# A graph convolution and routed feed-forward kernel: set-up transposes by unit-matrix products, moved weight loads, and a shorter main list

## The diff under test

The short transposes of the set-up (neighbouring block ends, run ends, carries, tile starts), which went through memory, are done by products with the unit matrix. The record store, the splits of the convolution weights and the bias come in another order. The two feed-forward weight matrices are loaded and split inside the first convolution, near its beginning and its end. The main table has 47 turns in place of 50, six oversize steps in place of five, and the rest list is worked off in pairs of turns; the last turn no longer prepares a next one.

```diff
-    MAIN_OCTS = -(-KSEL // (R * OCT))
-    MAIN = MAIN_OCTS * OCT
+    MAIN_TURNS = -(-KSEL // (R * TN)) - 3
+    MAIN = MAIN_TURNS * TN
+    MAIN_OCTS = -(-MAIN // OCT)
+    REST_PAIR = (MAIN_TURNS - 3) // 2
+    assert MAIN_TURNS % 2 == 1 and REST_PAIR == MAIN_OCTS - 2
     REST_OCTS = -(-(KSEL // NC + 1) * (NC - MAIN) // (R * OCT))
-    OVER_OCTS = 5
+    OVER_OCTS = 6
...
-        ident, ones = sb("ident", [P, P]), sb("ones", [P, P])
+        ident_w, ones = sb("ident", [P, P + 2]), sb("ones", [P, P])
+        ident = ident_w[:, 1:P + 1]
...
-            sp.wait_ge(q["cleared"], 2)
-            sp.dma_start(near_i[1:R, 0:1], dst_blk[0:R - 1, EB - 1:EB]).then_inc(q["near_in"], 16)
-            sp.dma_start(near_i[0:R - 1, 1:2], dst_blk[1:R, 0:1]).then_inc(q["near_in"], 16)
-            sp.dma_start(blk_last_i[:, :], dst_blk[:, EB - 1:EB].rearrange("p a -> a p")).then_inc(q["near_in"], 16)
-
-            sp.wait_ge(q["ends"], 1)
-            sp.dma_start(ends_dram.rearrange("c p -> p c"), run_end[:, :]).then_inc(q["dram_out"], 16)
-            sp.wait_ge(q["dram_out"], 16)
-            sp.dma_start(run_row[:, :, :], ends_dram[None, :, :]).then_inc(q["ends_in"], 16)
-            sp.wait_ge(q["carries"], 1)
-            sp.dma_start(carry_dram[None, :, :], carry_row[:, :, :]).then_inc(q["dram_out"], 16)
-            sp.wait_ge(q["dram_out"], 32)
-            sp.dma_start(carry_in[:, :], carry_dram.rearrange("c p -> p c")).then_inc(q["carry_ld"], 16)
-
-            sp.wait_ge(q["tables"], 1)
-            sp.dma_start(rec[0:E, :].rearrange("(p j) w -> p j w", p=R), stat[:, :, :]).then_inc(q["rec_out"], 16)
+            sp.wait_ge(q["rest_set"], 1)
             sp.dma_start(rec[E:E + EC, :], pad_rec[:, :]).then_inc(q["rec_out"], 16)
-
-            sp.wait_ge(q["cleared"], 1)
             sp.dma_start(rest_dram.rearrange("(p a) w -> p (a w)", p=R),
                          no_row[:, 0:2 * (REST_OCTS + 1) * OCT]).then_inc(q["rest_out"], 16)
-            sp.wait_ge(q["tables"], 2)
-            sp.dma_start(lo_dram.rearrange("(p k) -> p k", k=TN), lo_i[:, :]).then_inc(q["dram_out"], 16)
-            sp.wait_ge(q["dram_out"], 48)
-            sp.dma_start(lo_row[:, :], lo_dram[None, :]).then_inc(q["lo_in"], 16)
+            sp.wait_ge(q["rec_done"], 1)
+            sp.dma_start(rec[0:E, :].rearrange("(p j) w -> p j w", p=R), stat[:, :, :]).then_inc(q["rec_out"], 16)
+
             sp.wait_ge(q["rest_out"], 16)
             sp.wait_ge(q["rec_out"], 32)
-            sp.wait_ge(q["lo_in"], 16)
+            sp.wait_ge(q["lo_row"], 1)
...
-            octs = sp.value_load(oct_n[0:1, 0:1], min_val=MAIN_OCTS + 1, max_val=MAIN_OCTS + REST_OCTS)
+            pairs = sp.value_load(oct_n[0:1, 0:1], min_val=REST_PAIR + 1, max_val=REST_PAIR + REST_OCTS)
             overs = sp.value_load(over_n[0:1, 0:1], min_val=1, max_val=OVER_MAX)
...
+            sp.wait_ge(c["tab8"], MAIN_OCTS)
+            with sp.Fori(MAIN_OCTS, pairs + (MAIN_OCTS - REST_PAIR)) as m:
                 for w, tab in enumerate((n_tab, q_tab)):
                     rows = rest_dram.rearrange("(m c p) w -> m p c w", c=OCT, p=R)[ds(m - MAIN_OCTS, 1), :, :, w]
-                    sp.dma_start(tab[:, ds(OCT * m, OCT)], rows.rearrange("m p c -> (m p) c").bitcast(u32)).then_inc(c["rest_in"], 16)
...
-            last = MAIN_OCTS - 2
-            fetch_selected(2 * last + 3, 1, MAIN_OCTS)
-            store_selected(2 * last, 0)
-            fetch_selected(2 * last + 4, 0, 1, False, True)
-            store_selected(2 * last + 1, 1)
-            with pool.Fori(MAIN_OCTS, octs) as i:
-                fetch_selected(2 * i + 1, 1, i + (1 - MAIN_OCTS), False, True)
-                store_selected(2 * i - 2, 0)
-                fetch_selected(2 * i + 2, 0, i + (2 - MAIN_OCTS), False, True)
-                store_selected(2 * i - 1, 1)
+
+            with pool.Fori(REST_PAIR, pairs) as i:
+                fetch_selected(2 * i + 3, 1, i + (1 - REST_PAIR), False, True)
+                store_selected(2 * i, 0)
+                fetch_selected(2 * i + 4, 0, i + (1 - REST_PAIR), False, True)
+                store_selected(2 * i + 1, 1)
+            for n in range(3):
+                store_selected(2 * pairs + n, n % 2)
             for s in range(2):
-                store_selected(2 * last_oct + s, s)
-            for s in range(2):
-                pool.wait_ge(c[f"sc{s}"], 16 * TN * octs)
+                pool.wait_ge(c[f"sc{s}"], 16 * TN * (pairs + (2 - s)))
...
-            v.tensor_copy(dst_f, dst_i)
-            dve.wait_ge(q["near_in"], 48)
-            v.tensor_copy(blk_last[:, :], blk_last_i[:, :]).then_inc(q["blk_last_ok"], 1)
-            after(v.tensor_copy(near[:, :], near_i[:, :]), st)
+            after(v.tensor_copy(dst_f, dst_i), st)
+            dve.wait_ge(q["pool_const"], 2)
+            v.tensor_scalar(blk_diag[:, :], ident[0:R, 0:R], dst_f[:, EB - 1:EB], None, ALU.mult)
+            after(v.tensor_scalar(blk_ends[:, :], dst_f[:, 0:EB:EB - 1], 1.0, None, ALU.add), q["blk_last_ok"])
             v.tensor_tensor(goes_on[:, 1:EB], dst_f[:, 1:EB], dst_f[:, 0:EB - 1], ALU.is_equal)
+            v.tensor_tensor(wgb[0][:, 1:EB], dst_f[:, 0:EB - 1], dst_f[:, 1:EB], ALU.is_le)
+            dve.wait_ge(q["turned"], 1)
+            after(v.tensor_scalar(near[:, :], banks[1][0:R, 0:2], -1.0, None, ALU.add), st)
             v.tensor_tensor(goes_on[:, 0:1], dst_f[:, 0:1], near[:, 0:1], ALU.is_equal)
...
-            dve.wait_ge(q["blk_all"], 1)
+            dve.wait_ge(q["turned"], 2)
             for k in range(TN):
                 v.tensor_scalar(wgb[k][:, 0:R], banks[0][0:R, 0:R], thr[:, k:k + 1], 0.0, ALU.is_lt, ALU.add,
                                 accum_out=blk_f[:, k:k + 1])
             after(v.memset(carry_row[:, :, :], 0.0), st)
             after(v.tensor_copy(blk_u[:, :], blk_f[:, :]), q["blk_idx"])
-            weight_low(0)
-
-            dve.wait_ge(q["ends_in"], 16)
+
+            dve.wait_ge(q["turned"], 3)
+            v.tensor_copy(run_row[:, 4, :], banks[3][0:1, 0:R])
+            after(v.tensor_copy(run_row[:, 0:4, :].rearrange("a n p -> a (n p)"), banks[2][0:1, 0:4 * R]), st)
             v.tensor_tensor_scan(scan_row[:, 0, :], run_row[:, 1, :], run_row[:, 0, :], 0.0, ALU.mult, ALU.add)
             after(v.tensor_tensor_scan(scan_row[:, 1, ::-1], run_row[:, 3, ::-1], run_row[:, 2, ::-1], 0.0,
                                        ALU.mult, ALU.add), st)
             v.tensor_copy(carry_row[:, 0, 1:R], scan_row[:, 0, 0:R - 1])
             after(v.tensor_copy(carry_row[:, 1, 0:R - 1], scan_row[:, 1, 1:R]), q["carries"])
+            dve.wait_ge(q["turned"], 4)
+            after(v.tensor_copy(carry_in[:, :], banks[4][0:R, 0:2]), st)
+            v.tensor_tensor_scan(from_start, before, one, carry_in[:, 0:1], ALU.mult, ALU.add)
+            after(v.tensor_tensor_scan(to_end[:, ::-1], behind[:, ::-1], one, carry_in[:, 1:2], ALU.mult, ALU.add), st)
+
+            after(v.scalar_tensor_tensor(deg, from_start, -1.0, to_end, ALU.add, ALU.add), st)
+            v.reciprocal(stat[:, :, 2], deg)
+            v.tensor_copy(stat[:, :, 1], dst_f)
+            v.memset(stat[:, :, 3], 0.0)
+            dve.wait_ge(q["src_in"], 16)
+            after(v.tensor_copy(stat[:, :, 0].bitcast(i32), src_i), q["rec_done"])
...
-            for n in range(1, len(convs)):
+            for n in range(len(convs)):
                 weight_low(n)
-            dve.wait_ge(q["carry_ld"], 16)
-            v.tensor_tensor_scan(from_start, before, one, carry_in[:, 0:1], ALU.mult, ALU.add)
-            after(v.tensor_tensor_scan(to_end[:, ::-1], behind[:, ::-1], one, carry_in[:, 1:2], ALU.mult, ALU.add), st)
-
-            after(v.scalar_tensor_tensor(deg, from_start, -1.0, to_end, ALU.add, ALU.add), st)
-            v.reciprocal(stat[:, :, 2], deg)
-            v.tensor_copy(stat[:, :, 1], dst_f)
-            v.memset(stat[:, :, 3], 0.0)
-            dve.wait_ge(q["src_in"], 16)
-            after(v.tensor_copy(stat[:, :, 0].bitcast(i32), src_i), q["tables"])
-
             dve.wait_ge(q["row_in"], 16 * TN)
             for k in range(TN):
                 v.tensor_scalar(wgb[k], wg[k].bitcast(i32), thr[:, k:k + 1], 0.0, ALU.is_lt, ALU.add,
                                 accum_out=blk_cnt[:, k:k + 1])
             after(v.tensor_copy(lane_cnt[:, :], ones[0:R, 0:1]), st)
-            after(v.scalar_tensor_tensor(lo_f[:, :], blk_f[:, :], float(EB), blk_cnt[:, :], ALU.mult, ALU.add), st)
-            after(v.tensor_copy(lo_i[:, :], lo_f[:, :]), q["tables"])
-            weight_low(len(convs))
-
-            dve.wait_ge(q["lo_in"], 16)
+            after(v.scalar_tensor_tensor(lo_f[:, :], blk_f[:, :], float(EB), blk_cnt[:, :], ALU.mult, ALU.add), q["lo_done"])
+
+            dve.wait_ge(q["turned"], 5)
+            by_tile = "a (p k) -> a k p"
+            after(v.tensor_copy(lo_row[:, :].rearrange(by_tile, k=TN),
```

(162 more changed lines are left out.)

20 lines of the change are left out of this document (1 added, 19 removed).

## What the kernel has to compute

```python
def sage_conv(x, src, tgt, W_l, b, W_r):
    summed = segment_sum(x[src], tgt, num_segments=N)
    count = segment_sum(ones, tgt, num_segments=N)
    return (summed / maximum(count, 1.0)[:, None]) @ W_l + b + x @ W_r

def reference(x, ...):
    h = relu(sage_conv(layernorm(x), src, dst, W1_l, b1, W1_r))
    x = x + sage_conv(h, src, dst, W2_l, b2, W2_r)
    z = layernorm(x)
    weights = z @ wr + br
    idx = top_k(weights, 25000)[:24999]
    y = gelu(z[idx] @ w1 + fb1) @ w2 + fb2         # 256 -> 1024 -> 256
    return x + z + zeros.at[idx].set(y * weights[idx][:, None])
```

## Baseline

| quantity | value |
|---|---|
| time of the profiled execution | 3249.62 us |
| its span in the trace | 3247.9 us |
| TensorE busy | 3030.4 us (93%) |
| VectorE busy | 2546.9 us (78%) |
| ScalarE busy | 1715.5 us (53%) |
| GpSimd busy | 2084.3 us (64%) |
| TensorE busy from 80 to 100 us, granted clock | 11.62 of 20 us, 0.74 |
| TensorE busy from 100 to 160 us, granted clock | 60.00 of 60 us, 1.00 |
| gelu instructions, at eight for a turn | 416 |
| feed-forward products, first layer | 3 x 832 |

### Its profile

How to read it: one execution, slowest core, us unless ns; L and a number is a source line. 1 busy time by engine, 2 the same in 40 slices (tenths; PEclk the granted TensorE clock), 3 DMA queues, 4 the chain that set the end, 5 groups by cost and what they waited for, 6 DMA issues and landing times.

```text
span 3247.9 us, 77739 instructions
## 1 busy us (share of the span) xinstructions
PE 3030.4 (93%) x23566; PEld 2924.7 (90%) x23567; DVE 2546.9 (78%) x8136; ACT 1715.5 (53%) x3532; POOL 2084.3 (64%) x2361
## 2 busy tenths in 40 slices
PE   1899999999988999999999952999999999999998
PEld 0899999999988999999999951999999899999997
DVE  5888888888857999999999976777776677676765
ACT  1888888888875666666666630222222222222322
POOL 3666666666626655665666612778887787787774
PEclk9999999999999999999999975999999999999999
DMA  4677777777747888888888840121221222222110
GB/s 116 178 191 195 196 191 192 195 195 190 195 131 207 239 235 236 237 240 239 236 235 239 238 121 11 40 47 39 41 49 40 43 48 51 49 45 48 44 38 15
DMA packets 471240, 447.75 MB, mean 138 GB/s; under 512 B 171777, under 2 KB 426246, under 8 KB 471185
## 3 DMA queue, kind: packets, MB, share of 16 engines
q1 hardware_dynamic: 342721, 259.26, 28.4%
q0 software_dynamic: 126064, 184.75, 23.6%
q10 hardware_dynamic: 2400, 3.15, 0.3%
HBM read 318.02 MB, written 130.78 MB: 138 GB/s over the span
## 4 chain that ended last, share of the span: by engine, by line
PE 77%; POOL 9%; issue 7%; DVE 4%; DMA 2%; ACT 0%; SPq 0%; POOLq 0%; DVEq 0%; ACTq 0%
PE ps L1304 15%; PE ps L1302 15%; PE ps L1303 15%; PE ps L1316 14%; PE ps L1309 6%; POOL sb_X L389 3%; PE ps L1459 3%; PE ps L1458 3%; PE ps L1460 3%; POOL sb_SG L389 2%; POOL result L469 2%; PE ps L1324 2%; POOL rest_rows L476 1%; DVE sb_G L951 1%; DVE sb_U L1044 0%
## 5 line engine op out<-in xcount | busy, mean ns | idle before, releaser
L673 DVE TENSOR_TENSOR sb_U<-ps,sb_U 128x500 fp32r<-128x500 f32 x800 | 502.3, 669 | 212.6 <-ACT sb_U L1117 211.7
L389 POOL DMA_INDIRECT sb_G<-in_x,sb_idx x500 | 522.9, 1046 | 175.3 <-issue 175.3
L389 POOL DMA_INDIRECT sb_G<-hidden,sb_idx x500 | 519.2, 1038 | 176.2 <-issue 176.2
L1117 ACT ACTIVATE sb_U<-ps 128x500 fp32r<-128x500 f32 x800 | 437.7, 587 | 281.4 <-PE ps L1316 209.4
L1316 PE MATMUL ps<-sb_S,sb_G 128*128 128x100 f32 x4000 | 481.4, 276 | 33.0 <-ACT sb_G L1136 24.8
L1269 ACT ACTIVATE sb_GL<-ps,sb_fb_col 128x500 f32<-128x500 f32 x416 | 282.2, 678 | 431.6 <-PE ps L1460 403.7
L1316 PEld LDWEIGHTS ps<-sb_S,sb_G 128*128 128x128 f32 x4000 | 468.8, 194 | 34.2 <-issue 17.7
L1302 PE MATMUL ps<-sb_f_hi,sb_U 128*125 128x256 f32 x1664 | 471.4, 283 | 1.4 <-DVE sb_U L1046 1.2
L1303 PE MATMUL ps<-sb_f_lo,sb_U 128*125 128x256 f32 x1664 | 467.4, 281 | 0.0
L1304 PE MATMUL ps<-sb_f_hi,sb_U 128*125 128x256 f32 x1664 | 466.7, 280 | 0.0
L1262 ACT ACTIVATE sb_CTH<-ps 128x500 fp32r<-128x500 f32 x106 | 56.6, 586 | 543.8 <-PE ps L1309 543.8
(11 more groups left out here) (278 smaller groups left out, 8591.7 us busy)
## 6 DMA issues: line engine op xcount, KB each, us to landing
sb_X<-in_x SPq DMA_DIRECT2D x200, 448.0 KB
hidden<-sb_O SPq DMA_DIRECT2D x100, 448.0 KB
sb_X<-hidden SPq DMA_DIRECT2D x100, 448.0 KB
result<-sb_O SPq DMA_DIRECT2D x100, 448.0 KB
sb_X<-in_x SPq DMA_DIRECT2D x200, 52.0 KB
sb_edge_tab<-edge_records SPq DMA_DIRECT2D x500, 2.0 KB
sb_G<-in_x,sb_idx POOLq DMA_INDIRECT x500
sb_G<-hidden,sb_idx POOLq DMA_INDIRECT x500
```

What stands on the lines that cost most here:

```text
L389: gp.indirect_dma_start(out=out_t[:, j], out_offset=None, in_=table, in_offset=bass.IndirectOffsetOnAxis(ap=offsets[:, j:j + 1], axis=0), ...
L673: v.tensor_tensor(lo[:, s, d, :], banks[bank][:, 0:GN], hi[:, s, d, :].bitcast(fp32), ALU.subtract).then_inc(e["lo"], 1)
L1117: s_.activation((XTH if own else ATH)[:, s, d, :], banks[bank][:, 0:GN], ACT.Copy).then_inc(e["hi"], 1)
```

## Timing with the edit

The edit saved 1.3% of the run time.

| | before | after |
|---|---|---|
| median (lowest to highest), us | 3253.25 (3251.59 to 3255.27), 4 runs | 3211.39 (3211.33 to 3212.70), 4 runs |
| profiled execution / its span, us | 3249.62 / 3247.9 | 3211.33 / 3209.6 |
| TensorE busy | 3030.4 us (93%) | 3014.7 us (94%) |
| GpSimd busy | 2084.3 us (64%) | 2064.9 us (64%) |
| gelu instructions | 416 | 408 |

The ratio is 0.9872, 95% interval 0.9855 to 0.9889. One run more of the kernel before than at the head of the document stands in its median here.

A forecast was written before the change was run, and what follows sets the result against it. TensorE was taken to bound convolution groups from 100 us and feed-forward turns, a serial transfer chain the time before; 3252.8 - 21 - 23 - 1 + 4 = 3211.8, say 3212 us, between 3203 and 3220.

The forecast's parts named there:

- Set-up: Start of the first convolution: products replace four transfer waits, 25.1 us in all, at 1 us each; gain of 21 us.
- four waits for transfers: Set-up chain: block ends 7.57 us, run ends out 6.83 and back 2.62 us, tile starts out 8.12 us.
- counted at nothing: Set-up: carries and tile starts' way back given no gain, since record store, row lookups and VectorE's chain follow closely.
- The guess that it had waited: Set-up: the tile starts' 8.12 us way out probably held waiting behind the 781 KB record store, which now starts earlier.
- Weights inside the convolution: First convolution: two weight splits move from idle set-up time into TensorE-limited groups; 4 us of new stalls allowed.
- Feed-forward: Feed-forward part: 51 turns in all, one less, saves 23.0 us; last turn without transposes for missing rows saves about 1 us.
- slow case: Turn 47 waits 15 us for the longer list and four groups stall 10 us each: about 3263 us; slower 0.01.

## Looking back

### Why the prediction was right

The main cause of the 41.9 us by which the kernel became faster is a sum of two parts. The set-up's serial chain became 18.4 us shorter (first record load issued at 36.9 instead of 55.4 us), and since TensorE is busy all the time from the second group on (869 of the 869 us from 76 to the end of the first convolution), none of the lead is lost up to the feed-forward part, where it is 20.6 us. One feed-forward turn less is worth 23.0 us and a last turn without preparation 0.9 us, of which a longer list took some 6 us back. Done alone, the feed-forward part made the kernel 18.3 us faster; with the set-up part on top of it the last scatter came another 21.0 us earlier.

- **Set-up, forecast 21 us, measured 18.4.** The forecast took four waits for transfers away, 25.1 us, and put 1 us of products in place of each. The products cost more: 3.2 us for the run ends (12.57 to 15.79) and 3.0 us for the tile starts, since five and four fp32 products, seen as ten and eight records, go one after the other and copies from PSUM to one partition follow. So the block ends gave 4.9 us, where 6.6 were forecast (the chain now begins with the load of the edges, which lands at 5.83 us), and the run ends 6.3 where 7.5 were. The tile starts gave 7.0 us, nearly the 7.1 that were forecast, but only because their way back of 1.9 us, counted at nothing, went too. What lies between run ends and tile starts (carries, record store, VectorE's own chain), also counted at nothing, gave 0.2 us.
- **Which products count.** With the run ends alone sent through memory again the trip took 6.89 + 2.36 us and the span grew by 6.1 us: this wait was the price of the trip, and taking it away is worth all that the products don't cost. With the tile starts alone sent through memory again the way out took 1.41 us where it had taken 8.12 us, the first record load was issued only 1.1 us later, and the first convolution ended within 0.2 us of the full change. That transfer had mostly waited for other traffic: in the kernel before, the 781 KB record store was issued 2.8 us ahead of it, a 109 KB store 2.1 us ahead and a 1 MB weight load 2.3 us behind (which of them held it was not separated). The guess that it had waited was right, but the gain was booked on the products; it belongs to the order, in which the store starts at 25.0 us, the tile starts are ready at 31.6 us and no weight load is near.
- **Weights inside the convolution, forecast to cost 4 us: no cost that can be told from scatter.** The two VectorE splits still last 2.26 and 2.28 us, but from the second group to the end of the first convolution the runs with the weights there take 872.9 to 874.1 us and those with the weights in the set-up 873.1 to 873.7. Nor did the forecast see that the move is needed. It took both splits out of "idle set-up time", but in the kernel before one of them had held a gather for 2.40 instead of 1.0 us. With the loads and splits put back into the shortened set-up the first convolution ended 5.2 us later: a 1 MB load overlapped the second group's record loads (5.04 us to landing), a split held GpSimd for 2.3 us, and a later gather took 2.4 us longer to land, for which no cause was found. In the long set-up of before, the loads were over by 52.96 us, ahead of the first record load at 55.37; the shorter one has no such time left.
- **Feed-forward, forecast 23 us for the turn and 1 us for the last: the step that was missing is the list.** 408 gelu instructions at eight a turn are the 51 turns that were forecast, at 23.03 us each. The last scatter comes 22.2 us after the same one of the turn before, where the kernel before had 23.0. But the prediction counted the longer list as free, except in its slow case, in which turn 47 would wait for the list itself. What happened is something else: eight list columns more mean two more pairs of turns in which GpSimd needs 49.4 us against TensorE's 46.1, and the turns near 2490 to 2665 us are 12.95 us too long together, against 6.34 us before. In them VectorE waits 41.4 us for transfers that GpSimd issues. Spreading the same 48 columns over sixteen pairs instead of twelve made the kernel faster still, 3201.4 us, with VectorE's list work in its old place; these waits were gone and TensorE went at GpSimd's pace, 46.8 us a pair. GpSimd's pace is the cause, and not VectorE's work or the amount written.
- **The sum came out** by offsetting errors, which is luck. In the traces the parts up to the feed-forward part gain 20.6 us where 21 - 4 = 17 were forecast, and the feed-forward part 18.0 us where 24 were; 38.6 us together against 41, and the medians differ by 41.9 us, with 3.7 us of spread in the runs of the kernel before.

What stays open: the products for the block ends and the carries were not tried alone, and the 1.7 us gained between the end of the first convolution and the start of the feed-forward part belong to no row; the same stretch differs by 1.5 us among runs whose code there is the same.

The Trainium skill, page "SBUF — State Buffer", section "SBUF: two separate sides", says that VectorE and GpSimd share one pair of ports, over which a VectorE instruction with two inputs in SBUF contends with a GpSimd instruction that reads SBUF, and that the one that starts first holds the pair for its whole length while the other fully blocks. This case agrees: with the weights back in the set-up, a GpSimd copy that began 0.01 us after a split took 2.33 us instead of 0.2 us and ended with the split.

### To carry to other kernels

Price a short trip through memory by what it is made of and what is queued ahead of it: one with its own price (run ends) is worth replacing by products, one that mostly waits (tile starts) shrank from 8.12 to 1.41 us once the large transfers around it were gone. When a set-up is shortened, look again at what had been hidden in its idle time, here two 1 MB weight loads. And before a fixed piece of work such as list writes is added to some of the turns, compare what the engine that issues it needs for such a turn with the length of a turn: an engine at 64% of the span can still be the limit for 175 us. The same writes spread thinner cost less.

### What the runs showed of the hardware

- The same few KB cost very different times: 2.4 KB of run ends, stored in single 4-byte elements, took 6.83 and 6.89 us in two set-ups of different order, with nothing else in their queue; 2 KB of tile starts in 16-byte pieces took 1.41 us, and 8.12 us with 781 and 109 KB of stores issued just ahead and a 1 MB load just behind.
- GpSimd instructions that met VectorE's 128x2048 split waited for it also where they issue gathers. In GpSimd's timeline of the first convolution after the change, with the split running from 100.78 to 103.04 us:

```profile
100.20 1.00 POOL L373 DMA_INDIRECT sb_G<-in_x,sb_idx  x1 [0.30 <-issue]
101.50 2.41 POOL L373 DMA_INDIRECT sb_G<-in_x,sb_idx  x1 [0.30 <-issue]
```

The second lasts 1.41 us more than the first and ends 0.87 us after the split. It costs TensorE nothing there: TensorE is busy for all of 100 to 120 us.
